# Value products of the second layer: four key tiles together after every fourth score unit, in place of one after each

**Profiler page.** How to read it: one execution, slowest core, us unless ns; L and a number is a source line. 1 busy time by engine, 2 the same in 40 slices (tenths; PEclk the granted TensorE clock), 3 DMA queues, 4 the chain that set the end, 5 groups by cost and what they waited for, 6 DMA issues and landing times.

```text
span 241.7 us, 4717 instructions; the slowest of 8 cores (237.9 to 241.7 us)
## 1 busy us (share of the span) xinstructions
PE 224.8 (93%) x1774; PEld 166.6 (69%) x1774; DVE 184.2 (76%) x322; ACT 159.8 (66%) x277; POOL 74.4 (31%) x91
## 2 busy tenths in 40 slices
PE   3599999998799999889999999999999999999991
PEld 1499889986599897566666666666666666657771
DVE  0457996379954757999789789788898878996864
ACT  2536777045590225999888888989889877876710
POOL 9100496057360740006031031050220310461262
PEclk9999999999999999999999999999999999999997
DMA  6999920000014424961010010020110100001012
GB/s 129 277 295 312 308 71 3 3 0 0 0 35 102 106 51 104 214 151 51 1 48 20 5 48 15 14 56 3 33 33 4 43 24 0 0 3 46 0 46 87
DMA packets 14501, 16.55 MB, mean 68 GB/s; under 512 B 2960, under 2 KB 11152, under 8 KB 14480
## 3 DMA queue, kind: packets, MB, share of 16 engines
q1 hardware_dynamic: 14480, 16.26, 24.8%
HBM read 8.39 MB, written 1.05 MB: 39 GB/s over the span
## 4 chain that ended last, share of the span: by engine, by line
PE 74%; DVE 9%; POOL 5%; ACT 4%; DMA 3%; issue 2%; SPq 1%; POOLq 0%; DVEq 0%
PE PS L704 25%; PE PS L544 17%; PE PS L718 13%; PE PS L692 11%; POOL QO L440 5%; DMA xTin<-in_xT 3%; PE PS L642 3%; DVE nr L1111 2%; PE PS L738 2%; DVE rel L1012 2%; ACT nr L909 1%; PE PS L564 1%; DVE rf L1020 1%; PE PS L603 1%; DVE w L999 1%
## 5 line engine op out<-in xcount | busy, mean ns | idle before, releaser
L1111 DVE CUSTOM_DVE_ANT_0 nr<-PS,negmask 128x1024 f32<-128x1024 f32 x64 | 77.8, 1217 | 6.6 <-PE PS L692 5.0
L909 ACT ACTIVATE nr<-nr,least 128x1024 f32<-128x1024 f32 x64 | 73.4, 1147 | 2.8 <-DVE least L1111 2.6
L704 PEld LDWEIGHTS PS<-ident,nr 128*128 128x128 f32 x512 | 54.8, 141 | 28.2 <-issue 24.3
L704 PE MATMUL PS<-ident,nr 128*128 128x128 f32 x512 | 70.1, 279 | 2.0 <-ACT pt L939 1.3
L939 ACT ACTIVATE pt<-PS 128x512 f32<-128x512 f32 x64 | 38.0, 594 | 16.5 <-PE PS L704 15.8
L1196 DVE COPY pt<-PS 128x512 f32<-128x512 f32 x56 | 38.6, 689 | 8.9 <-PE PS L704 8.3
L692 PE MATMUL PS<-KS,QS 128*128 128x512 f32 x128 | 45.1, 433 | 0.0
L478 POOL TENSOR_TENSOR rrow<-rowsum,minus 128x8 f32<-128x8 f32 (+1 forms) x8 | 12.5, 1562 | 89.6 <-ACT nr L909 89.6
L718 PE MATMUL PS<-pt,vs 128*32 128x256 f32 x448 | 35.2, 390 | 0.0
L867 ACT ACTIVATE rel<-rf 128x512 fp32r<-128x512 f32 x16 | 10.1, 631 | 20.9 <-DVE rf L1020 20.9
L544 PE MATMUL PS<-v0h,rel 128*128 128x256 f32 x128 | 23.8, 284 | 0.0
(11 more groups left out here) (101 smaller groups left out, 260.9 us busy)
## 6 DMA issues: line engine op xcount, KB each, us to landing
negmask<-in_adj SPq DMA_DIRECT2D x4, 1024.0 KB, 13.0
KS<-k SPq DMA_DIRECT2D x16, 128.0 KB
KS<-k SPq DMA_DIRECT2D x24, 64.0 KB, 2.0
QS<-QO SPq DMA_DIRECT2D x48, 32.0 KB, 1.9
xTin<-in_xT SPq DMA_DIRECT2D x4, 256.0 KB, 6.8
xs<-in_x SPq DMA_DIRECT2D x1, 1024.0 KB, 14.2
QS<-qlo SPq DMA_DIRECT2D x24, 32.0 KB, 1.9
out<-x SPq DMA_DIRECT2D x3, 256.0 KB, 2.2
```

The lines of the kernel that those rows point to most:

```text
L704: last = nc.tensor.transpose(PS[:, 4 + k, i * P:(i + 1) * P], nr[:, u % NRING, t * P:(t + 1) * P], ident[:])
L909: act.activation(nr[:, u % NRING], nr[:, u % NRING], ACT.Exp, bias=least[:, u:u + 1], scale=-1.0, accum_out=rowsum[:, u:u + 1]).then_inc(p ...
L1111: v.tensor_tensor_reduce(out=nr[:, u % NRING], in0=PS[:, k:k + 2].rearrange("p k n -> p (k n)"), in1=negmask[:, q0 // P + qi], scale=1.0, ...
```

**Old kernel.**

| | us |
|---|---|
| median of three runs | 243.64 |
| lowest, highest run | 243.37, 243.73 |
| profiled execution, span of the slowest core (core 7) | 241.7 |
| spans of the eight cores | 237.9 to 241.7 |
| TensorE busy in the span | 224.8 (93%) |
| VectorE busy | 184.2 (76%) |
| ScalarE busy | 159.8 (66%) |
| GpSimd busy | 74.4 (31%) |

**Reference program.**

```python
q = (x @ Wq + bq).reshape(b, n, H, HD)      # k and v alike; H = 8, HD = 32
scores = jnp.einsum('bqhd,bkhd->bhqk', q, k) / jnp.sqrt(jnp.float32(HD))
scores = scores + (1.0 - adj)[None, None, :, :] * -1000000000.0
attn = jax.nn.softmax(scores, axis=-1)
out = jnp.einsum('bhqk,bkhd->bqhd', attn, v).reshape(b, n, d)
return out @ Wo + bo
```

**Modification.** In groups 1 to 6 the value products are no longer issued one key tile per unit. After units 3 and 7 of a group, those of key tiles 0 to 3 and 4 to 7 are issued together. Matmuls, operands, their order among themselves and their waits stay; the last group stays as it was.

```diff
 SUMS, COLS = 6, 7
+PV_BATCH = 4
 LAST = GROUPS - 1
@@
                     turn_rowsums(g - 1)
-                if 1 <= g < LAST:
-                    outputs(g - 1, r)
+                if 1 <= g < LAST and r % PV_BATCH == PV_BATCH - 1:
+                    for t in range(r + 1 - PV_BATCH, r + 1):
+                        outputs(g - 1, t)
                 if g == LAST:
                     for t in ((0, 1), (2, 3), (4,), (5,), (6, 7), (), (), ())[r]:
                         outputs(g - 1, t)
```

**Forecast.** The prediction took TensorE to bound the stretch before and VectorE's waits and slower pace to lengthen it after: 17.9 us per group for 16.7, six groups at about +1.0 making +6 us, so 249.5 us, range 244.5 to 256.

**Effect.** Run time went up by 1.0%.

The changed kernel took 246.13 us (median of four, 245.08 to 246.60) against 243.55 us (243.37 to 243.73) for the kernel before in the same comparison: a ratio of 1.0101, 95% interval 1.0081 to 1.0122. It is slower by 2.6 us, where 5.9 were forecast.

What follows compares the result with a forecast made beforehand.

Steps and rivals of the forecast that it cites:

- TensorE bounds the stretch before: In ordinary units before the change, TensorE's blocks start back to back: 2.06 us per unit, about 16.7 per group.
- A burst takes about 1.9 us: Four key tiles' value products together: 1.8 us if later tiles' weight loads hide under running products, 2.28 if not; 1.9 taken.
- TensorE alone saves 0.4 us per four units: In groups 1 to 6, with a burst at 1.9 us, TensorE by itself would save about 0.4 us per four units.
- VectorE, held in the burst and slower than TensorE between bursts, sets the new pace: Short units leave TensorE 1.49 us against VectorE's 1.91; in bursts VectorE masks only as far as buffers reach, then waits.
- The stretches from burst's end to burst's end take 8.5 us, and 9.4 where the output multiplication stands: After unit 3's burst 8.3 us, with handovers 8.5; after unit 7's, including 0.42 for output multiplication, 9.1, with handovers 9.4.
- A group gets 1.2 us longer, six groups +6 us after what is given back: Groups 1 to 6 take 17.9 us each in place of 16.7; after a little given back, about +1.0 each, +6 us.
- The strongest way to the other side, buffers that carry VectorE across the burst, so that TensorE stays the bound: Bursts of 1.8 us or less, carried by buffers, save about 0.3 us each, twelve times: 240 us; chance of faster 0.17.

**Why the direction was right and the size too large.**

**Main cause.** A unit is the scores of one head and 128 queries, eight units make a group, and the value products of four key tiles issued together after units 3 and 7 are a burst. Grouping the value products by four did shorten TensorE's work, by 1.19 us per group: with half of VectorE's masking and ScalarE's exponentials left out from both kernels, a group took 15.50 us in the changed one and 16.69 in the one before, and the kernels 234.49 and 241.20. With the whole work the saving turns into waits, and the group went from 16.69 to 17.05 us. The slowdown itself comes from one place in VectorE's order: the output multiplication waits for the end of the burst at unit 7 and stood in front of a mask that could have run inside the burst; VectorE idled 1.37 us there. With the mask put first the idle time fell to 0.23 us, the group to 16.57, and the changed kernel took 243.44 us in place of 246.13, at 0.998 (0.9955 to 1.0005) of the kernel before; the same move in the kernel before left its group at 16.69.

What is left, 16.57 against 15.50, is the missing gain. In the three units without value products behind a burst VectorE needs 1.74 us each where TensorE needs 1.41, and it cannot do that work ahead: its next instruction, a copy, waits for the transposes behind the burst (1.51 us idle around the end of the burst at unit 3). Leaving out half of ScalarE's exponentials alone left the group at 17.05 us, so ScalarE did not hold that group; masking was never lightened alone, so how much of the 1.07 us VectorE's pace is worth by itself is not shown.

**Step by step.** The prediction forecast 249.5 us, 5.9 above the time before; the kernel took 246.13, 2.6 above it in its own comparison.

- *TensorE bounds the stretch before.* Right: lightening VectorE and ScalarE in the kernel before left its group at 16.69 us.
- *A burst takes about 1.9 us.* Right: 1.86. A block of one, two and four key tiles takes 0.57, 1.00 and 1.86 us to the next transposes, so each further tile adds 0.43 and a block costs 0.14 once. The Trainium skill ("TensorEngine Tiling (Array Packing)", Tiling Modes, Key Properties) says that a change of tiling mode drains TensorE. The trace agrees with a cost of going from full-width work to the four strips of 32 columns and back, the 0.14 us, though no run here separates a drain from the first weight loads.
- *TensorE alone saves 0.4 us per four units.* Too small: 0.6 (half of 1.19), since scores that are followed by transposes in place of value products also hand over 0.08 us earlier. It changed little in the time, because VectorE holds the group after the change.
- *VectorE, held in the burst and slower than TensorE between bursts, sets the new pace.* Right: with half of the masking and of the exponentials left out the group fell to 15.50 us, with half of the exponentials alone it stayed at 17.05.
- *The stretches from burst's end to burst's end take 8.5 us, and 9.4 where the output multiplication stands.* This step failed. They took 8.29 and 8.76. The sum added the lengths of mask and copy, 1.22 + 0.69 = 1.91 us, and then a handover of 0.2 to 0.3. In the trace the next instruction of VectorE starts before the one ahead of it has ended: mask to copy 1.14 us, copy to mask 0.60, together 1.74. In the longer stretch VectorE went from the output multiplication at 161.96 to the end of the third copy at 167.61, 5.65 us, where 6.15 and 0.3 of handovers were set. In the shorter stretch the first copy came 1.13 us after the burst, where 0.85 was set for the transposes, and three copies and two masks took 4.19, where 4.5 and 0.2 were set. The timeline of the kernel before showed that pace already, a mask 0.61 us after the start of a copy of 0.69:

```profile
149.44 0.69 DVE L1196 COPY pt<-PS 128x512 f32<-128x512 f32 x1
150.05 1.22 DVE L1111 CUSTOM_DVE_ANT_0 nr<-PS,negmask 128x1024 f32<-128x1024 f32 x1
```

The failed step matters for more than the size. Before, the same units took 8.45 and 8.24 us, so the forecast had both stretches get longer, by 0.05 and 1.16; in the runs the first got shorter by 0.16 and only the one with the output multiplication longer, by 0.52. That this place is the worse one was right; its extra was set at 0.9 and is 0.48 (17.05 less 16.57).

- *A group gets 1.2 us longer, six groups +6 us after what is given back.* Mis-sized with the stretches: a group got 0.36 us longer, and the sum from the first transposes to the end is 2.3 us. Group 6 lost 0.7 of it, twice the others; in it VectorE also handles the first output tiles, which the sum had no term for.
- *The strongest way to the other side, buffers that carry VectorE across the burst, so that TensorE stays the bound.* It did not happen with bursts of four, but mostly does with bursts of two: with two key tiles after every second unit the kernel took 241.28 us, 0.9891 (0.9864 to 0.9919) of the kernel before, and two units took 3.94 us, about TensorE's own sum, except at the group's end (4.41).

**What to carry to other kernels.**

Grouping like work on the engine that bounds saves its switching, but in this case it was kept only as far as the next engine could follow: compare the pace of the next engine in the stretches without the grouped work with that of the first, and the length of a burst with the work that the next engine can do inside it. When a burst is lengthened, look at what the next engine does first behind it; an instruction that waits for the burst's result should stand behind work that can run inside the burst. The pace of a saturated engine is read from start to start in the timeline, not from the sum of lengths.

**What the runs showed of the hardware.**

On VectorE, back to back, a mask of 1.22 us and a copy of 0.69 recur every 1.74 us, not 1.91: each starts 0.07 to 0.09 us before the recorded end of the one ahead. Value products of one key tile on four strips of 32 columns cost TensorE 0.57 us as a block of their own, but only 0.43 each as further tiles in a block (1.00 for two, 1.86 for four).
